# Attention projections of a decoder layer as three rounded passes over split weights and rows, on eight cores

## The chip, the cores and the metric

The kernel runs on all 8 cores of one Trainium2 chip. Each core takes 2 of the 16 sequences and nothing is exchanged between cores. The metric is the device time of the slowest core, in microseconds (us). Cores 0 to 3 are one die, cores 4 to 7 the other.

## The reference

One decoder layer over `x` (16 sequences of 56 rows, 256 wide) and a context of 1500 rows per sequence:

```python
# self attention, 16 heads of 128, on layernorm(x)
q, k, v = (einsum('bpd,hde->bphe', h, W) + b for W, b in (Q, K, V))   # d = 256, h*e = 2048
q, k = rotary(q), rotary(k)
s = where(causal, q @ k / sqrt(128), 0)
w = sign(s) * exp(abs(s) - max(abs(s)));  w = w / (sum(abs(w)) + 1e-6)
x = x + (w @ v) @ W_O + b_O
# cross attention block: fp8-rounded projections of layernorm(x) (q, qx, k, v), attention over x itself,
# attention of qx over the 1500 context rows (keys and values from w_kv_x, keys layer-normed), wproj of both
x = x + block(layernorm(x), ctx)
# mixture of 16 experts, 4 chosen, clamped swiglu
x = x + moe(rmsnorm(x))
```

Everything is float32, so each matmul of importance is done either in plain fp32 or as three passes over operands split into a rounded part (`_hi`, type fp32r) and the rest (`_lo`).

## The kernel before

A core holds 112 rows (2 sequences of 56). The program has four phases, each with one function per engine: `attention_phase`, `cross_phase`, `context_phase`, `expert_phase`. Within a phase, every engine walks the same list of steps (`attention_order`, `cross_order`, `context_order`), sorted by hand-written times (`A_...`, `X_...`, `C_...` constants), and takes from it the steps that have work for it. So an engine does its steps in a fixed order and waits at each for semaphores. SyncE (SP) issues nearly all DMAs from its own lists (`attention_loads` and so on), also in order, with a wait where a buffer must be free. ScalarE issues three DMAs at its very start: half 0 of the context key weights, the first context part, half 1 of the key weights (L457 to L459).

Attention phase, the parts that the change and the prediction touch:

- `turn_x`: PE transposes the layer-normed rows, ScalarE copies them out as `xT` (L463).
- `project` c (12 chunks, the order q, k, v for each of 4 quads of heads): 112 rows by 512 columns, `xT` against the loaded weight chunk `w` (512 KB, ring of `NW` = 4), two fp32 matmuls (L634, two records each), then one fp32r matmul that adds the bias (L638). It waits for the weights' DMA (`weights_there`). The result lies in one of two PSUM buffers `pj`.
- after a q or k chunk: ScalarE `copy` (L473), GpSimd and VectorE `rotate` (L534, L535, L578), VectorE `rotated` (L586), PE `turn`, ScalarE `turn_read`; after a v chunk ScalarE `values`.
- the heads of a quad: score, mask, sign, exp, sum, weigh, turn_w, mix, out, add.
- woven in between are units of the context keys: `key_centre`, `key_hi`, `key_lo` make the split key weights (four quarters, L556 to L562 on VectorE, L466 on ScalarE); each `k_project` unit is six fp32r matmuls of 512 columns (L222), followed by `k_square` on ScalarE (L180) and `k_sums` on VectorE (L206). 24 of the 48 units are in this phase, 24 in the cross phase. `ctx_hi`, `ctx_lo` split the context parts (L173, and L187 on GpSimd).

Cross phase: a layer norm, `source` steps that quantise the rows (L104 to L108 on VectorE), 12 `project` chunks in plain fp32 (L972), the same kind of chains. Context phase: scores against the context keys (L1410), softmax, transposes (L1418), `mix` (L1432), and at its end the output projection, whose 16 weight parts are loaded into a ring of six buffers (L1216), split by ScalarE (`p_hi`, L1286) and by GpSimd and VectorE in turns (`p_lo`, L1196) and used by PE (L1458). Loading part c waits for `p_lo` of part c - 6. `mixture` (L1274) copies the mix out for `out` (L1443), and `quantise` (L1374, L104 to L108) follows.

## Time and profile before

| | |
|---|---|
| three runs | 401.93, 403.76, 404.19 us; median 403.76 |
| the profiled execution | 402.9 us, of which the slowest core's span is 401.1 us |
| PE busy | 371.6 us, 93% of the span |
| VectorE (DVE) busy | 245.6 us, 61% |
| ScalarE (ACT) busy | 226.8 us, 57% |
| GpSimd (POOL) busy | 141.7 us, 35% |
| DMA | 53.21 MB, mean 133 GB/s |

The profile is that of the slowest core of one execution. Matmuls are pipelined: the time that one record takes is longer than the time until the next one starts, so the distance between starts is what a matmul costs on PE. The other engines' records overlap a little in the same way.

### The profile page before, as it was taken

How to read it: one execution, taken by the hardware profiler on the slowest of the kernel's cores; microseconds unless marked ns; L12 is line 12 of the kernel's file. 1: busy time of each engine (PE TensorE's matmuls, PEld its weight loads, DVE VectorE, ACT ScalarE, POOL GpSimd, SP SyncE). 2: the span in 40 equal slices, each digit the busy share in tenths (PEclk: the TensorE clock that was granted, in tenths of full speed). 3: DMA queues.
4: the chain of work that ended last, by engine and by line, in shares of the span. 5: the costliest groups of instructions: out<-in, count | busy, mean ns of one | idle time of the engine just before them, and what ended most of it. 6: DMA issues, size and time to landing. Idle time of an engine off the chain costs nothing.

```text
span 401.1 us, 5894 instructions; the slowest of 8 cores (395.6 to 401.1 us)
## 1 busy us (share of the span) xinstructions
PE 371.6 (93%) x2009; PEld 299.1 (75%) x2009; DVE 245.6 (61%) x564; ACT 226.8 (57%) x452; POOL 141.7 (35%) x129
## 2 busy tenths in 40 slices
PE   4697999998999998988899999998999999889997
PEld 4355766886766775677679999997999988757775
DVE  1873746653684677872554465338336475799994
ACT  1253676543757776561878567356546664546642
POOL 2232458648356453571103021003110154534430
PEclk9599999999999999998999999999999999998999
DMA  6938171650564320016586514134452038999500
GB/s 128 320 91 210 61 232 31 187 180 0 126 156 139 132 98 6 12 68 146 129 204 171 148 45 149 45 77 117 116 137 99 26 107 249 333 302 337 180 1 13
DMA packets 21133, 53.21 MB, mean 133 GB/s; under 512 B 2816, under 2 KB 7888, under 8 KB 20976
## 3 DMA queue, kind: packets, MB, share of 16 engines
q1 hardware_dynamic: 20288, 51.53, 44.4%
q10 hardware_dynamic: 816, 1.30, 1.6%
q8 instruction: 17, 0.28, 0.3%
q14 instruction: 12, 0.10, 0.1%
HBM read 52.62 MB, written 0.21 MB: 132 GB/s over the span
## 4 chain that ended last, share of the span: by engine, by line
PE 65%; DVE 16%; DMA 6%; ACT 6%; issue 4%; POOL 2%; SPq 1%; DVEq 0%; POOLq 0%; ACTq 0%
PE banks L1432 15%; PE banks L222 11%; PE banks L1410 10%; PE banks L1679 4%; PE banks L1418 4%; PE banks L634 3%; PE banks L972 3%; PE banks L1693 3%; DMA a_b_raw<-attn_b_dram 2%; DMA w<-w_dram 2%; PE banks L669 2%; ACT c_P L1248 2%; DMA inv_dev<-deviation_rows 1%; DVE c_P L1349 1%; DVE kss L206 1%
## 5 line engine op out<-in xcount | busy, mean ns | idle before, releaser
L1364 DVE TENSOR_TENSOR PT_lo<-banks,PT_hi 125x512 fp32r<-125x512 f32 x42 | 27.7, 685 | 38.0 <-ACT PT_hi L1261 37.9
L1261 ACT ACTIVATE PT_hi<-banks 125x512 fp32r<-125x512 f32 x42 | 23.8, 596 | 37.9 <-PE banks L1418 37.9
L1432 PE MATMUL banks<-PT_hi,c_c_hi 125*128 125x256 f32 (+1 forms) x144 | 44.3, 308 | 0.2 <-issue 0.2
L1432 PE MATMUL banks<-PT_lo,c_c_hi 125*128 125x256 f32 (+1 forms) x144 | 43.3, 301 | 0.0
L1432 PE MATMUL banks<-PT_hi,c_c_lo 125*128 125x256 f32 (+1 forms) x144 | 43.3, 300 | 0.0
L1320 POOL TENSOR_TENSOR c_c_lo<-sq,c_c_hi 125x768 fp32r<-125x768 f32 x8 | 14.9, 1871 | 78.3 <-ACT c_c_hi L1294 78.3
L180 ACT ACTIVATE sq<-banks 125x512 f32<-125x512 f32 x48 | 28.8, 599 | 23.0 <-PE banks L222 22.8
L206 DVE TENSOR_REDUCE kss<-sq 125x4 f32<-125x512 f32 x48 | 32.4, 681 | 14.2 <-ACT sq L180 13.9
L198 POOL TENSOR_TENSOR krs<-kss,mhalf 125x16 f32<-125x16 f32 x12 | 35.4, 2948 | 1.0
L1410 PE MATMUL banks<-cT_hi,q_hi 128*128 128x500 f32 x84 | 35.0, 416 | 0.6 <-ACT rows L237 0.6
L1410 PE MATMUL banks<-cT_hi,q_lo 128*128 128x500 f32 x84 | 33.5, 399 | 0.0
L1410 PE MATMUL banks<-cT_lo,q_hi 128*128 128x500 f32 x84 | 33.3, 396 | 0.0
L634 PE MATMUL banks<-w,a_xT 128*112 128x512 f32 x48 | 24.6, 639 | 6.1 <-DMA w<-w_dram 6.1
L1255 ACT ACTIVATE c_P<-c_P,c_rsum 128x500 f32<-128x500 f32 x42 | 28.5, 704 | 2.5 <-DVE c_rsum L1359 2.5
L1248 ACT ACTIVATE c_P<-c_P,c_ebias 128x1500 f32<-128x1500 f32 x14 | 21.7, 1549 | 13.7 <-DVE c_ebias L1355 13.7
L1418 PE MATMUL banks<-ident,c_P 128*125 128x128 f32 x168 | 24.2, 278 | 4.6 <-ACT c_P L1255 3.4
L1349 DVE CUSTOM_DVE_ANT_0 c_P<-banks,inv_dev 128x1500 f32<-128x1500 f32 x12 | 20.6, 1719 | 12.1 <-PE banks L1410 12.1
L1418 PEld LDWEIGHTS banks<-ident,c_P 128*125 128x125 f32 x168 | 22.0, 187 | 8.0 <-ACT c_P L1255 6.4
L1432 PEld LDWEIGHTS banks<-PT_hi,c_c_hi 125*128 125x128 f32 x144 | 27.2, 189 | 0.7 <-issue 0.4
L1432 PEld LDWEIGHTS banks<-PT_lo,c_c_hi 125*128 125x128 f32 x144 | 27.3, 189 | 0.5
L1432 PEld LDWEIGHTS banks<-PT_hi,c_c_lo 125*128 125x128 f32 x144 | 27.3, 189 | 0.0
L972 PE MATMUL banks<-w,b_xq 128*112 128x512 f32 x48 | 22.6, 594 | 0.7 <-ACT tok L840 0.7
(300 smaller groups left out, 929.5 us busy)
## 6 DMA issues: line engine op xcount, KB each, us to landing
w<-w_dram SPq DMA_DIRECT2D x24, 512.0 KB, 6.3
d_w_raw<-w_dram SPq DMA_DIRECT2D x8, 512.0 KB, 10.3
d_w<-w_dram SPq DMA_DIRECT2D x15, 256.0 KB, 11.1
stageT<-ctxT_dram SPq DMA_DIRECT2D x14, 250.0 KB, 6.0
sq<-ctx_dram SPq DMA_DIRECT2D x8, 375.0 KB
stageT<-proj_w_dram SPq DMA_DIRECT2D x9, 256.0 KB, 5.5
...
```

The costliest lines, as they stand in the source:

```text
L180: act.activation(k.sq[u % 4], k.p_keys[u % 2][0:TT_C], ACT.Square, scale=float(D) ** -0.5).then_inc(k.k_squared, 1)
L198: pool.tensor_tensor(out, sums, half, ALU.pow).then_inc(k.k_powed, 1)
L206: dve.tensor_reduce(out, k.sq[u % 4], AX_X, ALU.add).then_inc(k.k_summed, 1)
L222: ins = pe.matmul(k.p_keys[u % 2][0:TT_C].rearrange("p g e -> p (g e)"), x[:, kc, t0:t0 + TT_C], w[:, kc, half * CH:(half + 1) * CH], star ...
L634: pe.matmul(k.pj[n % 2], xT[:, kc, :], k.w[n % NW][:, kc, :], start=kc == 0, stop=False)
L972: ins = pe.matmul(k.pj[n % 2], xq[:, X_SOURCE[kind], kc, :], k.w[(NA + n) % NW][:, kc, :], start=kc == 0, stop=kc == KC - 1)
L1248: act.activation(P[i % 2][:], P[i % 2][:], ACT.Exp, scale=SCALE, bias=ebias[:, i % 2:i % 2 + 1], accum_out=esum[:, i % 4:i % 4 + 1]).then_ ...
L1255: act.mul(at, at, rsum[:, i % 4:i % 4 + 1]).then_inc(scaled, 1)
L1364: dve.tensor_tensor(k.PT_lo[0:TT_C, at[0], at[1], :], turned_at(i, r), k.PT_hi[0:TT_C, at[0], at[1], :].bitcast(F32), ALU.subtract).then_i ...
L1410: ins = pe.matmul(scores(i)[:, t, :], x[:, kc, b, m * QR:(m + 1) * QR], c[:, kc, :], start=n == 0, stop=n == len(terms) - 1)
L1418: ins = pe.transpose(turned_at(i, r)[:, a, :], P[i % 2][:, j * TT_C:(j + 1) * TT_C], k.ident[:])
L1432: ins = pe.matmul(mixed_at(n, kc), c[:, j, kc * 128:(kc + 1) * 128], p[0:TT_C, slots(n), j, :], start=j == 0 and t == 0, stop=j == NT_C - ...
```

## The change

The 12 `project` chunks of the attention phase no longer run as two plain fp32 matmuls. ScalarE writes a rounded copy of each weight chunk (`weights_hi`, into a ring of three buffers that lie in `q_lo`, unused in this phase), VectorE writes the rest over the loaded chunk (`weights_lo`). The rows are split in the same way: ScalarE writes `x_hi` where it wrote `xT`, VectorE writes `x_lo`. A chunk is then six fp32r matmuls and the bias one. PE waits for `weights_hi` and `weights_lo` instead of for the DMA. The key weights and the first context part stay on ScalarE's queue. The step times of all phases have other values, and with them the order of steps on every engine and of loads on SP.

```diff
-def weights_there(pe, k, c):
-    pe.wait_ge(k.w_loaded[c % NW], 16 * (c // NW + 1))
+def weights_there(eng, k, c):
+    eng.wait_ge(k.w_loaded[c % NW], 16 * (c // NW + 1))
+def weights_hi(act, k, c):
+    weights_there(act, k, c)
+    wait(act, k.projected, c - 2)
+    act.activation(k.w_hi(c), k.w[c % NW][:], ACT.Copy).then_inc(k.w_hi_done, 1)
+def weights_lo(dve, k, c):
+    dve.wait_ge(k.w_hi_done, c + 1)
+    dve.tensor_tensor(k.w_lo[c % NW][:], k.w[c % NW][:], k.w_hi(c).bitcast(F32), ALU.subtract).then_inc(k.w_lo_done, 1)
...
-A_UNIT_PARTS = ((14, 0.39, 12.18), (10, 12.44, 15.89))
+A_SPLITS = ((12, -0.87, 11.88),)
+A_SPLIT_LAG = 0.5
+A_UNIT_PARTS = ((16, 0.93, 11.71), (8, 11.88, 15.35))
...
-A_CONTEXT = {"key_centre": (-5.8, -5.78, -0.8, 0.42), "key_hi": (-1.67, -0.16, 1.05, 1.59), "key_lo": (-1.81, -1.66, 1.27, 2.86)}
+A_CONTEXT = {"key_centre": (-8.82, -8.72, -0.3, -0.0), "key_hi": (-1.19, -0.24, 1.22, 1.6), "key_lo": (-4.22, -2.97, 1.84, 2.62)}
...
-A_FIRST_LOADS = {"x": -13.15, "biases": -7.48, "tables": -5.62, "vectors": 0.45, "out_bias": 0.64}
-A_FIRST_WEIGHTS = (-10.29, -4.52, -2.59, -0.21)
-A_WEIGHT_LEAD = 3.4
-A_PART_LOADS = (-5.06, -3.44, -2.82, -0.62, 0.24, 5.25, 8.32, 10.5, 14.48)
+A_FIRST_LOADS = {"x": -7.73, "biases": -8.08, "tables": -3.88, "vectors": -3.84, "out_bias": -1.7}
+A_FIRST_WEIGHTS = (-9.09, -3.86, -3.07, -1.03)
+A_WEIGHT_LEAD = 3.96
+A_PART_LOADS = (-6.04, -3.55, -3.05, -1.79, 0.11, 2.65, 7.33, 11.18, 14.12)
...
+    for c, at in enumerate(spread(*A_SPLITS)):
+        steps += [(at, "weights_hi", c), (at + A_SPLIT_LAG, "weights_lo", c)]
...
-                    act.activation(xT[:], k.tp[:, 0:KC, :], ACT.Copy).then_inc(x_copied, 1)
+                    act.activation(x_hi[:], k.tp[:, 0:KC, :], ACT.Copy).then_inc(x_hi_done, 1)
+                if step == "weights_hi":
+                    weights_hi(act, k, n)
...
+                if step == "turn_x":
+                    dve.wait_ge(x_hi_done, 1)
+                    dve.tensor_tensor(x_lo[:], k.tp[:, 0:KC, :], x_hi[:].bitcast(F32), ALU.subtract).then_inc(x_lo_done, 1)
...
+                if step == "weights_lo":
+                    weights_lo(dve, k, n)
...
-                        pe.wait_ge(x_copied, 1)
-                    weights_there(pe, k, n)
+                        pe.wait_ge(x_hi_done, 1)
+                    pe.wait_ge(k.w_hi_done, n + 1)
...
-                        pe.matmul(k.pj[n % 2], xT[:, kc, :], k.w[n % NW][:, kc, :], start=kc == 0, stop=False)
+                        pe.matmul(k.pj[n % 2], x_hi[:, kc, :], k.w_hi(n)[:, kc, :], start=kc == 0, stop=False)
+                    if n == 0:
+                        pe.wait_ge(x_lo_done, 1)
+                    for kc in range(KC):
+                        pe.matmul(k.pj[n % 2], x_lo[:, kc, :], k.w_hi(n)[:, kc, :], start=False, stop=False)
+                    pe.wait_ge(k.w_lo_done, n + 1)
+                    for kc in range(KC):
+                        pe.matmul(k.pj[n % 2], x_hi[:, kc, :], k.w_lo[n % NW][:, kc, :], start=False, stop=False)
...
-X_UNIT_PARTS = ((8, -12.1, -1.75), (16, -1.66, 10.44))
+X_UNIT_PARTS = ((7, -12.31, -5.22), (17, -0.6, 10.38))
...
-C_MIX = (2.37, 2.31, 1.32, 1.41, 1.39, 1.9)
-C_GROUP_LAGS = {"mixture": 1.58, "out": 2.31, "quantise": 2.22}
-C_SPLIT = ((4, 13.23, 14.89), (10, 15.37, 17.44), (2, 17.79, 19.23))
-C_PROJECT = ((5, 14.98, 17.13), (11, 19.6, 20.78))
+C_MIX = (2.41, 2.44, 1.39, 1.37, 1.93, 2.53)
+C_GROUP_LAGS = {"mixture": 1.41, "out": 2.12, "quantise": 3.27}
+C_SPLIT = ((4, 14.31, 14.82), (10, 15.02, 16.3), (2, 18.82, 23.93))
+C_PROJECT = ((5, 16.73, 17.58), (11, 19.02, 19.99))
```

What the new numbers do to the orders, sorted out by hand:

- SP's first loads were x, w0, biases, tables, w1, context 1, context 2, w2, out, context 3, w3, context 4, vectors, w4. They become w0, biases, x, tables, w1, vectors, context 1, w2, context 2, out, context 3, out bias, w3, w4, context 4.
- ScalarE's first steps become turn_x, ctx_hi 0, key_hi 0, weights_hi 0, key_hi 1, weights_hi 1, copy 0, ctx_hi 1, key_hi 2, weights_hi 2, copy 1, key_hi 3.
- VectorE's first steps become key_centre 0, key_centre 1, key_lo 0, turn_x, key_lo 1, weights_lo 0, key_centre 2, key_centre 3, weights_lo 1, rotate 0, rotated 0, weights_lo 2, key_lo 2, rotate 1, key_lo 3, rotated 1, weights_lo 3.
- In the cross phase PE does 8 key units ahead of the first `project` where it did 11, and VectorE does one `k_sums` between the first `source_q` and the first `stats` where it did three.
- At the end of the context phase ScalarE splits parts 0 to 13 of the output projection after its last `hi` and ahead of `mixture` 5; it split parts 0 to 3 between the steps of the last chunk and parts 10 to 15 behind `mixture` 5.

## Rows read from the trace of the kernel before

**Rows 1.** Span and granted clock: slowest core, another, their die.

```profile
core 0: 401.1 us, clock 0.979
core 1: 396.8 us, clock 0.983
die 0 (median of its cores): 396.8 us, clock 0.985
```

**Rows 2.** Waits of PE on core 0: total us, times, longest.

```profile
PE banks L634 <- DMA w<-w_dram: 6.1, 2, 3.4
```

**Rows 3.** Busy time by stage: length, PE, PEld, DVE, ACT, POOL, clock, DMA.

```profile
10.00:20.00 10.00, 6.69 (x12) 3.25 (x13) 8.18 (x14) 2.46 (x5) 2.60 (x3) 0.59 1.01 320
...
36.50:70.40 33.90, 33.81 (x157) 22.83 (x158) 18.93 (x41) 21.44 (x47) 18.80 (x17) 1.00 0.40 135
...
100.00:182.00 82.00, 77.59 (x377) 55.85 (x376) 57.98 (x195) 56.02 (x148) 41.52 (x42) 1.00 0.32 90
```

**Rows 4.** Chain that ended last: start us, us, what.

```profile
2.21 9.23 DMA a_b_raw<-attn_b_dram
...
28.00 8.54 DMA w<-w_dram
36.59 1.97 PE banks L634 x4
...
41.02 1.72 PE banks L634 x4
42.97 1.38 PE banks L222 x6
...
48.51 0.78 PE banks L650 x8
...
97.04 1.98 PE banks L669 x8
```

**Rows 5.** Order of time, start of the span: start us, us, instruction.

```profile
3.36 0.43 DVE L282 BATCH_NORM_STATS2 a_stats<-x 112x6 f32<-112x256 f32 x1 [3.36 <-DMA x<-x_dram]
...
5.12 0.41 DVE L277 TENSOR_SCALAR a_xn<-x,a_rstd,a_shift 112x256 f32<-112x256 f32 x1
...
6.10 0.36 ACT L463 ACTIVATE a_xT<-banks 128x224 f32<-128x224 f32 x1 [2.14 <-PE banks L619]
...
14.17 0.69 DVE L558 TENSOR_TENSOR spare<-spare,a_w_mean 128x512 f32<-128x512 f32 x1
...
14.89 0.63 ACT L466 ACTIVATE wk_hi<-spare 128x512 fp32r<-128x512 f32 x1 [2.02 <-DVE spare L558]
...
15.69 0.69 DVE L558 TENSOR_TENSOR spare<-spare,a_w_mean 128x512 f32<-128x512 f32 x1
```

**Rows 6.** Instructions of one line: duration ns min/median/max, first and last start.

```profile
L128 ACT ACTIVATE PT_hi<-d_w_raw x6: 1040/1049/1053, 355.2 to 385.4; 128x1024 fp32r<-128x1024 f32 x6
...
L1614 DVE TENSOR_TENSOR d_x_lo<-d_xT,d_x_hi x1: 384/384/384, 350.9 to 350.9; 128x224 fp32r<-128x224 f32 x1
...
L562 DVE TENSOR_TENSOR wk_lo<-spare,wk_hi x4: 683/688/1331, 16.3 to 24.7; 128x512 fp32r<-128x512 f32 x4
...
L534 POOL TENSOR_TENSOR spare<-spare,tables x8: 737/1244/1258, 17.7 to 69.8; 112x256 f32<-112x256 f32 x8
...
L535 POOL TENSOR_TENSOR spare<-spare,tables x8: 730/737/746, 18.4 to 70.5; 112x256 f32<-112x256 f32 x8
```

**Rows 7.** The chain in the cross phase, the last `k_sums` ahead of the statistics.

```profile
115.90 0.69 DVE kss L206
```

**Rows 8.** Order of time, end of the context phase, ScalarE and VectorE.

```profile
330.18 0.63 ACT L1286 ACTIVATE PT_hi<-c_stage 128x512 fp32r<-128x512 f32 x1 [2.65 <-DMA c_stage<-proj_w_dram]
334.22 0.66 ACT L1274 ACTIVATE c_UT<-banks 128x256 f32<-128x256 f32 x2 [3.40 <-PE banks L1432]
...
344.26 0.48 DVE L1395 SCALAR_TENSOR_TENSOR x<-banks,c_osc,x 112x256 f32<-112x256 f32 x1 [0.82 <-PE banks L1459]
```

**Rows 9.** The loads of the projection parts (L1216), from request to landing.

```profile
DMA to landing us min/median/max: 2.6/5.6/6.7
```

More of the change, by code:

```diff
@@ L312, in in_order @@
     return [(name, n) for time, name, n in sorted(steps, key=lambda step: step[0])]
[L317 to L334 removed]
+A_VALUES = 1.42
+A_CHUNK_LAGS = {"copy": 0.49, "rotate": 1.45, "rotated": 1.75, "turn": 1.73, "turn_read": 2.28}
+A_SPLITS = ((12, -0.87, 11.88),)
+A_SPLIT_LAG = 0.5
+A_HEAD_LAGS = {"score": 2.25, "mask": 3.74, "sign": 4.39, "exp": 4.88, "sum": 5.24, "weigh": 6.12, "turn_w": 5.35, "turn_w_read": 6.35, "mix": 7.88, "mix_read": 9.27, "out": 9.68, "add": 11.11}
+A_UNIT_LAGS = {"k_project": -0.12, "k_square": 0.9, "k_sums": 1.92}
+A_UNIT_PARTS = ((16, 0.93, 11.71), (8, 11.88, 15.35))
+A_POWER_LAG = 4.2
+A_CONTEXT = {"key_centre": (-8.82, -8.72, -0.3, -0.0), "key_hi": (-1.19, -0.24, 1.22, 1.6), "key_lo": (-4.22, -2.97, 1.84, 2.62)}
+A_SCALES = 6.4
+A_PART_LAGS = {"ctx_hi": -2.99, "ctx_lo": 0.07}
+A_TURN_KEYS = {"keys_turn": 5.17, "keys_turn_read": 6.28}
+A_FIRST_LOADS = {"x": -7.73, "biases": -8.08, "tables": -3.88, "vectors": -3.84, "out_bias": -1.7}
+A_FIRST_WEIGHTS = (-9.09, -3.86, -3.07, -1.03)
+A_KEY_LOADS = (-7.25, -3.85)
+A_WEIGHT_LEAD = 3.96
+A_OUT_LOADS = (-2.63, 8.88, 14.05, 19.15)
+A_PART_LOADS = (-6.04, -3.55, -3.05, -1.79, 0.11, 2.65, 7.33, 11.18, 14.12)
 def spread(*parts):
@@ L388, in attention_phase @@
         ve, shift, rstd = sb("ve", [T2, 1]), sb("shift", [T2, 1]), sb("rstd", [T2, 1])
-        xn, xT = sb("xn", [T2, C]), sb("xT", [128, KC, T2])
+        xn, x_hi, x_lo = sb("xn", [T2, C]), sb("x_hi", [128, KC, T2], F32R), sb("x_lo", [128, KC, T2], F32R)
         b_raw, b_r = sb("b_raw", [HOT, CH]), k.q_lo[0:HOT].rearrange("p k b s -> p (k b s)")[:, 0:CH]
@@ L1765, in decoder_layer @@
         k.b_loaded, k.b_ready, k.hot_done, k.loaded = (sig(name) for name in ("b_loaded", "b_ready", "hot_done", "loaded"))
+        k.w_hi_done, k.w_lo_done = sig("weights_hi_done"), sig("weights_lo_done")
         k.projected, k.q_lo_done = sig("projected"), sig("q_lo_done")
@@ L1830, in decoder_layer @@
                 k.in_scale, k.in_rec = sb(heads, "in_scale", [128, 4, KC]), sb(heads, "in_rec", [128, 4, KC])
-                k.w = ring(heads, "w", NW, [128, KC, CH])
+                k.w, k.w_lo = [], []
+                for j in range(NW):
+                    start["w"] = -(-nc.sbuf_base // 32) * 32
+                    k.w += [sb(heads, f"w{j}", [128, KC, CH])]
+                    k.w_lo += [nc.alloc_sbuf_tensor_at(f"w_lo{j}", [128, KC, CH], F32R, offset=start["w"])]
+                hi_in_q = [k.q_lo[:].rearrange("p k b s -> p (k b s)")[:, CH + j * KC * CH:CH + (j + 1) * KC * CH] for j in range(3)]
+                k.w_hi = lambda c: hi_in_q[c % 3].rearrange("p (k n) -> p k n", k=KC)
                 k.wkT = sb(heads, "wkT", [128, G, KC, 128])
```

67 lines of the change are left out of this document (29 added, 38 removed).

## The prediction

> **What bounds the kernel now.** I read the spans of all cores first, because the time is that of the slowest. Core 0 needs 401.1 us where the median of its die is 396.8 [rows 1]. So the reader should ask of every term whether it acts on core 0 alone or on all cores. The waits of PE come next: on core 0 it waits 6.1 us for weights, in two waits, the longer 3.4 [rows 2], so the other 2.7. The chain of waits places them: the first is the start, the second is chunk 4, whose weights were requested at 28.00 and came 8.54 us later, at 36.54 [rows 4]. SP had stood in front of the load of context part 4 until a buffer was free, and the weights were queued behind it. After that the chain is matmul upon matmul, and the table by stages says so too: from 36.5 to 70.4 us PE is busy 33.8 of 33.9, VectorE 18.9 (56%), ScalarE 21.4 (63%) [rows 3]. In that stretch a saving on PE is a saving of time as long as the helpers keep up. The start is different. From 10 to 20 us the granted clock is 0.59, mostly the lower of its two levels (1.2 GHz), after PE had idled; VectorE is busy 8.2 of 10 us, PE 6.7 [rows 3]; and what starts VectorE is the landing of the biases at 11.44 (2.21 + 9.23 [rows 4]).
>
> **What a chunk costs on PE.** The four records of a chunk's two fp32 matmuls take 1.72 us in the chain, the six fp32r matmuls of a key unit, of the same 512 columns, take 1.38 [rows 4]. A chunk therefore saves 0.34 us at full clock, 12 chunks 4.1, and the 8 chunks from chunk 4 on 2.7.
>
> **What is added.** Each chunk adds a 128x1024 copy on ScalarE; the same shape takes 1.05 us elsewhere [rows 6]. It adds a 128x1024 subtraction on VectorE, which the trace has only at 128x512, 0.69 us [rows 6]. I take 1.2, between 1.05 (no faster than ScalarE) and 1.38 (twice the half). In all 12.6 us of ScalarE and 14.4 of VectorE, plus 0.38 for `x_lo` [rows 6]. In the PE-bound stretch, 8 chunks put 8.4 on ScalarE and 9.6 on VectorE; two more key units now lie in it and add about 1.2 to each. That makes 31.0 and 29.7 us of work in a stretch of 33.9 - 2.7 + 2 x 1.38 = 34.0 us, 91% and 87%. It fits, with 3 and 4 us to spare, so the work itself costs nothing; if the slack were gone, each further microsecond would be one of time. In-order queues at 90% seldom fit perfectly. ScalarE's new step also waits for a DMA, and copies, squares and exponentials stand behind it. I take 0.8 us of PE waits, between 0 and 4.
>
> **The start.** The first row load goes from first to third on SP's queue. Today x is first and its statistics begin at 3.36 [rows 5]; the biases, behind x and w0, come at 11.44 [rows 4]. In the new order x has w0 and the biases in front, about the bytes that the biases have in front now, so I take 11.4 for x, between 5 (it passes w0) and 12.5. From the landing to the end of the layer norm are 2.2 us (3.36 to 5.53) and to the end of ScalarE's copy 3.1 (6.46) [rows 5]. So VectorE comes to the bias copy at 13.6 and not at 11.46, 2.1 us later. From there to the first quarter of the key weights are 3.4 us today (to 14.89 [rows 5]): key_hi 0 begins at 17.0 and ends at 17.7, and weights_hi 0 ends at 18.7. VectorE in the meantime does key_centre 1 (1.5, as from 14.86 to 16.38 [rows 5]), key_lo 0 (0.7), `x_lo` (0.4), key_lo 1 (0.7) and weights_lo 0 (1.2), to 21.6. PE ends chunk 0 near 23. Its queue is idle or at half clock there, so this does not add up one for one. What counts is when it can begin chunk 4. VectorE still has to do, up to weights_lo 2, two centrings (3.8: one like that, one of 2.3 beside GpSimd), two splits (2.4) and one rotation in two parts (1.3): 29.1. Behind it come the two last key_lo and a rotation (2.7, to 31.8); PE's turn 1 (0.4), key unit 3 (1.4), chunk 3 with its bias (1.6), score 0 (0.8) and key unit 4 (1.4 [rows 4]) are then 5.6 us, so chunk 4 begins at 37.4. Its weights are no longer late: w4 is now ahead of context part 4 and is requested when chunk 0 is done, near 23; even 8.5 us bring it to 31.5. Today chunk 4 begins at 36.59 [rows 4], 2.7 us of that being the late weights. The start therefore loses 0.8 us: what the removed wait gives, the later start takes, and a little more.
>
> **Cross phase.** Its orders are new, its work is not. Three `k_sums` of 0.69 us, of which the last is shown, stand in the chain ahead of the first statistics [rows 7], and two leave: 1.4 us less. Against this PE has three key units fewer (4.2 us) to fill the time before the first chunk, which moves forward by 1.4 to 2.8 only; it will idle for some 1.4. Those units can fill later gaps: in this phase PE is idle 4.4 of 82 us [rows 3]. I take -0.8, between -3 (all present gaps filled, the new one stays) and +1.4 (none filled).
>
> **End of the context phase.** This is the edit that I distrust. Parts 0 to 13 are now split before `mixture` 5, which today starts at 334.2 the moment PE has finished [rows 8]. Part 12 may be loaded only when part 6 is split, and part 6 only when part 0 is: two rounds of landing, now starting near 324, because the splits follow the last `hi`. ScalarE already waits 2.65 us for one of these parts [rows 8]; they take 2.6 to 6.7 us to land, 5.6 in the median [rows 9]. With 2.6 the second round is over by 334 and, as one split leaves VectorE's work behind the last quantisation, the residual (344.26 today [rows 8]) gains 1.2. With 5.6 `mixture` 5 waits to 339 and the residual loses 2.8, the rest of its 5 us going on behind PE's other chunks. I take +0.6, nearer the middle.
>
> **Sum.** Start +0.8, chunks -2.7, their waits +0.8, cross -0.8, end +0.6: -1.3 us. From the profiled execution's 402.9 this gives 401.6. That execution was 0.9 under the median of the runs, so on the scale of the median 403.8 it is 402.5.
>
> **A rule that speaks against it.** The second input of `weights_lo` may collide with GpSimd. The trace shows such a thing: of two equal halves of the rotation, L535 always takes 0.74 us and L534 a median of 1.24, and one VectorE subtraction of key weights, run beside a GpSimd instruction, took 1.33 for 0.69 [rows 6]. By the Trainium skill, SBUF — State Buffer, section Who interferes with whom, a VectorE instruction with two SBUF inputs and a GpSimd instruction that reads SBUF exclude each other for their whole length; by that rule the trace agrees, and the rival below is what would follow.
>
> **Rivals.**
>
> 1. *The helpers fall behind (slower).* Each of the 12 subtractions meets a rotation or a context split on GpSimd and one of the two is held 0.6 us, the excess seen above. That is 7 us, most of it in the chain copy, rotate, turn that PE follows. VectorE has 4 us of slack, but not where the holds fall; I let 4 through: 406.5. For it: L534's excess now, without these subtractions. Against it: GpSimd is busy 18.8 of 33.9 us [rows 3], so many will miss. Its point: 5.3 us held in all, 0.44 per chunk, would take the slack and the 1.3 of the forecast. Chance 0.15.
> 2. *x comes early.* It lands near 5 in spite of w0; the bias copy starts at 11.4 as now and the start gains 2.4: 400.1. Against it: the biases' 9.2 us behind w0 [rows 4]. Chance 0.12.
> 3. *Second round of parts late.* The end costs 2.8: 404.7. Chance 0.15.
> 4. *The orders fit better than I see.* The cross phase fills its gaps and ScalarE never waits: -3: 399.5. Chance 0.15.
> 5. *The wait for weights moves but stays.* ScalarE stands before weights 4 or 7 on the core with slow transfers, with everything behind it; 2.7 us come back: 405.2. w7 is again behind a context load. Chance 0.08.
> 6. *My forecast*, 402.5, own range 401 to 404.5. Chance 0.35.
>
> **Range and chances.** From rivals 2 and 4 together with the low side of my own to rival 1: 399 to 407, one tenth left out at each end. No change can be told within 0.5%, 401.7 to 405.8. Faster: rivals 2 and 4 and a third of my own, 0.39. Same: more than half of my own, half of 3 and 5, 0.32. Slower: rival 1, the other half of 3 and 5, a remainder: 0.29.
>
> **What would show it.** On the changed kernel x should land near 11.4 and the first L282 instruction start there; if it starts before 8, the start is wrong. PE should wait for no weights' DMA at chunk 4, which begins near 37.4; the key weights' VectorE steps should be in the chain before it. A chunk's passes should start 1.38 us apart from first to bias. `weights_lo` should take 1.1 to 1.4 us, and above 1.6 in the mean rival 1 holds. The attention phase's last `out`, which ends near 99.0 today on core 0 [rows 4], should end near 97.9; on core 1, which has no 2.7 us wait today, it should end later than now, since it pays for the start and gets no wait back. The difference between core 0 and its die should shrink from 4.3 us. `mixture` 5 tells of the end: whether ScalarE waits before it for part 12 or 13. I am wrong in kind if PE shows waits for ScalarE or VectorE of more than 2 us in total between chunk 4 and the last `out`.

## The result, and the profile after

The changed kernel takes 407.37 us (median of 12 runs, 404.69 at the lowest), the kernel before 402.85 in the runs beside it; the ratio is 1.0148, 95% interval 1.0122 to 1.0174. It is slower by about 6 us. I had forecast 402.5, a gain of 1.3 us, so the sign is wrong. (Every ratio leaves out the executions in which one die was slowed down, here 432 us and more; the medians of the others are 406.9 and 401.1 us.)

The spans of the profiled execution, which took 404.69 us:

```profile
core 0: 402.7 us, clock 0.992
core 2: 402.8 us, clock 0.991
die 0 (median of its cores): 401.8 us, clock 0.991
```

Against [rows 1] core 0 grows by 1.6 us only, its die by 5.0. As forecast, the gap between core 0 and its die has closed; it closed because the others came up, not because core 0 went down.

To place this I read from both traces, on every core, the start of a few marks: VectorE's first statistics (x has landed), the first projection matmul, the bias matmul of chunk 4, the last `out` matmul of attention, the first context score, and the start of the last closing instruction (L1655 before, L1686 after). Medians over the eight cores, in us:

| | x there | first projection | chunk 4 | last `out` | from it to first score | from there to the end mark |
|---|---|---|---|---|---|---|
| before | 3.1 | 10.4 | 35.3 | 96.0 | 83.2 | 214.9 |
| after | 10.6 | 18.2 | 40.1 | 100.6 | 85.1 | 212.9 |

So attention loses 4.6 us and cross 1.9, and context with what follows gains 2.0. All that attention loses is lost at chunk 4 (4.8); from chunk 4 to the last `out` it is 60.7 us before and 60.1 after, although 8 chunks are cheaper there and the same 19 key units lie in it. On core 0 alone chunk 4's bias goes from 38.0 to 40.0.

Between 22 and 34 us the chain of what ended last, here on core 1 (start, us, what), shows who sets the pace before chunk 4:

```profile
22.73 1.78 DVE w_lo L278
24.51 1.16 DVE tok L602
...
25.69 0.69 DVE tok L610
26.38 1.14 DVE w_lo L278
27.52 0.60 DVE wk_lo L586
28.12 1.38 DVE tok L602
...
29.91 0.68 DVE wk_lo L586
30.59 1.58 DVE tok L610
...
32.22 0.60 PE banks L675 x4
32.82 1.41 PE banks L222 x6
34.23 0.46 PE banks L658 x2
34.69 0.47 PE banks L662 x2
35.16 0.47 PE banks L665 x2
35.63 0.23 PE banks L669
```

It is VectorE from one instruction to the next, and several take far longer than the 0.69 and 1.22 us they need (L602 1.38, L610 1.58, L278 1.78). PE follows only at 32.2. The last lines show a chunk: 0.46 + 0.47 + 0.47 and the bias, where the plain one had 1.72 and the bias [rows 4].

The groups of the attention phase on core 0 (busy us, mean ns; then idle time before them) and, in order of time, one such meeting on core 0:

```profile
L278 DVE TENSOR_TENSOR w_lo<-w,q_lo 128x1024 fp32r<-128x1024 f32 x12 | 16.0, 1331 | 4.0 <-ACT q_lo L272 4.0
L187 POOL TENSOR_TENSOR cT_lo<-stageT,cT_hi 128x500 fp32r<-128x500 f32 x6 | 10.7, 1775 | 2.4 <-ACT cT_hi L173 2.4
L602 DVE TENSOR_TENSOR tok<-spare,tables 112x512 f32<-112x512 f32 x8 | 10.0, 1253 | 0.0
L553 POOL TENSOR_TENSOR spare<-spare,tables 112x256 f32<-112x256 f32 x8 | 9.6, 1195 | 19.8 <-ACT spare L492 19.8
L610 DVE TENSOR_TENSOR tok<-tok,spare 112x512 f32<-112x512 f32 x8 | 6.8, 852 | 0.1
```

```profile
26.90 2.50 POOL L553 TENSOR_TENSOR spare<-spare,tables 112x256 f32<-112x256 f32 x1 [1.12 <-ACT spare L492]
26.97 1.22 DVE L278 TENSOR_TENSOR w_lo<-w,q_lo 128x1024 fp32r<-128x1024 f32 x1
...
28.71 1.96 DVE L602 TENSOR_TENSOR tok<-spare,tables 112x512 f32<-112x512 f32 x1
29.37 0.74 POOL L554 TENSOR_TENSOR spare<-spare,tables 112x256 f32<-112x256 f32 x1
30.08 2.20 POOL L187 TENSOR_TENSOR cT_lo<-stageT,cT_hi 128x500 fp32r<-128x500 f32 x1
```

L553 needs 0.75 us and takes 2.50 beside `weights_lo`; then L602, which needs 0.69, takes 1.96 beside L553's end and L554. Each engine holds the other in turn. With 1.21 us for L278 and 0.69 for the other two, VectorE loses 1.4 + 4.5 + 1.3 = 7.2 us in attention. In the kernel before, its rotations and `key_lo` (L578, L586, L562) have means of 0.69, 0.73 and 0.85 us, a loss of 1.0 us in all.

The stages of core 0 (length, then busy us of PE, PEld, DVE, ACT, POOL), up to chunk 4, from there to chunk 11 and to the last `out`, and the cross phase in three pieces:

```profile
0.00:40.00 40.00, 26.05 (x107) 19.99 (x108) 27.70 (x41) 15.63 (x25) 13.38 (x18) 1.00 0.68 176
40.00:76.80 36.80, 35.78 (x192) 28.47 (x191) 32.71 (x53) 29.70 (x58) 26.24 (x21) 1.00 0.46 144
76.80:100.50 23.70, 21.96 (x118) 17.68 (x117) 12.40 (x26) 11.43 (x24) 15.82 (x11) 1.00 0.32 89
```

```profile
100.50:114.60 14.10, 12.53 (x53) 8.85 (x51) 8.21 (x20) 8.54 (x23) 5.61 (x6) 1.00 0.26 64
114.60:170.60 56.00, 55.03 (x256) 37.64 (x257) 40.16 (x154) 37.74 (x106) 28.64 (x32) 1.00 0.33 102
170.60:185.50 14.90, 12.03 (x75) 10.12 (x73) 8.85 (x25) 9.16 (x21) 7.53 (x6) 1.00 0.14 52
```

From chunk 4 to chunk 11 PE is busy 35.8 of 36.8 us, VectorE 89% and ScalarE 81%, for 56% and 63% before [rows 3]. In the cross phase PE idles 1.6, 1.0 and 2.9 us.

### The profile page after: what moved, and what is told of

Same layout as the page of the kernel before. It is cut to its first block, busy times and chain, and to the rows that moved or that the text cites. A ratio compares the mean times of both kernels' runs of the same rounds, so it can differ in the third digit from the quotient of the medians.

```text
span 402.8 us, 5977 instructions; the slowest of 8 cores (398.4 to 402.8 us)
## 1 busy us (share of the span) xinstructions
PE 368.3 (91%) x2033; PEld 303.0 (75%) x2033; DVE 262.4 (65%) x577; ACT 238.1 (59%) x464; POOL 152.1 (38%) x129
## 4 chain that ended last, share of the span: by engine, by line
PE 67%; DVE 15%; ACT 7%; DMA 4%; issue 4%; POOL 3%; SPq 0%; DVEq 0%; ACTq 0%; POOLq 0%
PE banks L1463 14%; PE banks L1441 12%; PE banks L222 11%; PE banks L1449 4%; PE banks L1710 4%; PE banks L1003 4%; PE banks L1724 3%; DMA x<-x_dram 2%; ACT c_P L1279 2%; DMA w<-w_dram 2%; DVE w_lo L278 2%; PE banks L700 1%; PE banks L1474 1%; PE banks L1698 1%; ACT tok L871 1%
## 5 line engine op out<-in xcount | busy, mean ns | idle before, releaser
L180 ACT ACTIVATE sq<-banks 125x512 f32<-125x512 f32 x48 | 28.6, 597 | 13.2 <-PE banks L222 13.2
L1441 PE MATMUL banks<-cT_hi,q_hi 128*128 128x500 f32 x84 | 35.3, 420 | 0.6 <-ACT rows L237 0.6
L1463 PEld LDWEIGHTS banks<-PT_lo,c_c_hi 125*128 125x128 f32 x144 | 27.4, 190 | 0.6
L222 PE MATMUL banks<-wk_hi,PT_hi 128*125 128x512 f32 x48 | 22.4, 466 | 0.4 <-ACT sq L180 0.3
## 6 DMA issues: line engine op xcount, KB each, us to landing
d_w_raw<-w_dram SPq DMA_DIRECT2D x8, 512.0 KB, 10.8
d_w<-w_dram SPq DMA_DIRECT2D x15, 256.0 KB, 10.8
```

Of the source, the lines that this page charges most:

```text
L180: act.activation(k.sq[u % 4], k.p_keys[u % 2][0:TT_C], ACT.Square, scale=float(D) ** -0.5).then_inc(k.k_squared, 1)
L222: ins = pe.matmul(k.p_keys[u % 2][0:TT_C].rearrange("p g e -> p (g e)"), x[:, kc, t0:t0 + TT_C], w[:, kc, half * CH:(half + 1) * CH], star ...
L1441: ins = pe.matmul(scores(i)[:, t, :], x[:, kc, b, m * QR:(m + 1) * QR], c[:, kc, :], start=n == 0, stop=n == len(terms) - 1)
L1463: ins = pe.matmul(mixed_at(n, kc), c[:, j, kc * 128:(kc + 1) * 128], p[0:TT_C, slots(n), j, :], start=j == 0 and t == 0, stop=j == NT_C - ...
```

## Experiments

All kernels below were timed beside the kernel before. The table gives for each the same marks as above (medians over the cores of its profiled execution) and the ratio of its time to that of the kernel before.

| | x | first proj. | chunk 4 | last `out` | to score | to end | ratio (95%) |
|---|---|---|---|---|---|---|---|
| changed kernel | 10.6 | 18.2 | 40.1 | 100.6 | 85.1 | 212.9 | 1.0148 (1.0122 to 1.0174) |
| e1 x first | 3.0 | 16.2 | 38.2 | 98.3 | 85.1 | 212.9 | 1.0069 (1.0040 to 1.0099) |
| e2 old later orders | 11.3 | 18.9 | 41.5 | 102.2 | 83.2 | 216.5 | 1.0146 (1.0101 to 1.0191) |
| e3 GpSimd writes | 11.4 | 18.9 | 38.6 | 98.1 | 85.1 | 212.2 | 1.0053 (1.0023 to 1.0083) |
| e4 keys on SP | 5.9 | 13.8 | 36.4 | 97.3 | 85.1 | 213.7 | 1.0030 (1.0001 to 1.0059) |
| e5 passes alone | 3.1 | 15.2 | 41.1 | 110.7 | 83.2 | 215.5 | 1.0379 (1.0344 to 1.0414) |
| e6 orders alone | 11.0 | 15.8 | 38.9 | 100.2 | 85.1 | 213.4 | 1.0128 (1.0095 to 1.0162) |
| e8 three mends | 3.1 | 13.2 | 36.0 | 96.4 | 83.2 | 212.8 | 0.9984 (0.9957 to 1.0011) |
| e9 long writes | 11.8 | 19.4 | 39.2 | 97.8 | 85.1 | 213.9 | 1.0033 (1.0004 to 1.0061) |
| e10 plain, long writes | 11.2 | 16.0 | 35.6 | 96.8 | 85.1 | 214.4 | 1.0043 (1.0013 to 1.0073) |
| e11 rotate from PSUM | 11.4 | 19.0 | 39.9 | 99.7 | 85.1 | 212.4 | 1.0080 (1.0046 to 1.0114) |
| e12 keys first | 3.0 | 13.9 | 36.5 | 96.9 | 83.2 | 212.9 | 0.9988 (0.9961 to 1.0016) |
| e13 and from PSUM | 2.8 | 13.5 | 34.8 | 94.5 | 83.2 | 213.0 | 0.9922 (0.9894 to 0.9950) |
| e14 e13, plain | 2.9 | 10.9 | 33.0 | 94.2 | 83.2 | 214.0 | 0.9901 (0.9865 to 0.9937) |
| e15 e13, split first | 3.0 | 14.5 | 35.8 | 95.2 | 83.2 | 212.8 | 0.9900 (0.9872 to 0.9929) |
| e16 cross units | 11.8 | 19.3 | 41.4 | 101.8 | 87.6 | 213.2 | 1.0214 (1.0169 to 1.0259) |

The stretch from the last `out` to the first score varies by 0.1 us between cores and kernels of the same cross orders (e16 apart), so it reads finely. The start varies by 1 to 2 us with the landings.

**e1: x first on SP.**

```diff
-A_FIRST_LOADS = {"x": -7.73, ...
+A_FIRST_LOADS = {"x": -13.15, ...
```

> The changed kernel with the row load first on SyncE's queue again, all else equal. Theory A (the late rows cost the start): x lands before 6 us, the bias copy on VectorE begins near 11.5 instead of 14.1, the attention phase's last output step moves from 101 to about 98.5 on the slowest core, and the time falls by 2 to 3 us, to 404.5 to 405.5. Theory B (VectorE and GpSimd hold each other, and the full queues of the helpers set the pace): the earlier start is eaten in the queues between chunk 4 and the last chunk, and less than 1 us of it is left, 406.5 to 407.5.

404.37 us: 0.8% of the 1.5% is gone, a little more than theory A said. But x lands 7.6 us earlier and chunk 4 comes only 1.8 earlier. On core 0 VectorE is done with the layer norm at 5.7 and then waits for the biases, and ScalarE for its first context part:

```profile
3.51 0.43 DVE L295 BATCH_NORM_STATS2 a_stats<-x 112x6 f32<-112x256 f32 x1 [3.51 <-DMA x<-x_dram]
...
12.37 0.43 DVE L568 CAST q_lo<-a_b_raw 128x512 fp32r<-128x512 f32 x1 [6.69 <-DMA a_b_raw<-attn_b_dram]
...
12.91 0.62 ACT L173 ACTIVATE cT_hi<-stageT 128x500 fp32r<-128x500 f32 x1 [6.09 <-DMA stageT<-ctxT_dram]
```

On core 6 the biases were there at 8.06, and its chunk 4 came at 34.8 for 39.2 on core 0. The start waits for the last of several transfers, and x first puts the others later: w0, requested first at 0.74 us in the changed kernel and there after 3.3 us on core 0, is requested at 1.19 here and takes 10.1.

**e2: the cross and context phases' step times as before**, all X and C constants.

```diff
-X_VALUES = 0.8
+X_VALUES = 1.42
...
-C_SCORE = (-0.37, 0.1, 0.12)
+C_SCORE = (-0.27, 0.0, 0.07)
...
```

> The changed kernel with the cross phase's and the context phase's step times (X and C constants) as they were before. Theory C (the new cross order costs 1.8 us by the stage marks, the new context order gives some 1.5 to 2.5 back): the two nearly cancel, 406.5 to 408.5, with the first projection of the cross phase to the first context score at 66 to 69 us for 71 now, and from there to the end 214 to 216 us for 213. Rival (the cross phase is longer because of what attention leaves behind, not for its order): the stretch stays at 71 us and the time is 408 to 410.

408.12 us, a ratio as that of the changed kernel. The marks say that this is a sum of two: cross is back at 83.2, so its 1.9 us are due to its new orders and not to what attention leaves behind; context and the rest are at 216.5. Four of its cores reach chunk 4 31.0 us after x and four 29.5, as all do in the changed kernel; the four late ones have a stretch at the lower granted clock in front of it (see e10).

**e3 and e9: GpSimd's rotation as writes.** e3 has one write for each multiplication, e9 two, so that GpSimd takes as long as its multiplications need. Both leave the sine part of the rotary embedding out. The edit of e9:

```diff
-pool.tensor_tensor(dst[:, :, :, 0], src[:, :, :, 1], nsin, ALU.mult)
-pool.tensor_tensor(dst[:, :, :, 1], src[:, :, :, 0], sin, ALU.mult).then_inc(crossed_done, 1)
+link(pool.memset(dst[:, :, :, 0], 0.0))
+link(pool.memset(dst[:, :, :, 1], 0.0))
+link(pool.memset(dst[:, :, :, 0], 0.0))
+pool.memset(dst[:, :, :, 1], 0.0).then_inc(crossed_done, 1)
```

> The changed kernel with GpSimd's two multiplications of the rotation replaced by writes of zero into the same places; the sine part of the rotary embedding is left out. These writes read nothing. Theory B (holds between VectorE and GpSimd): the means of the weights subtraction, of VectorE's two rotation steps and of the sum of the helpers fall to 1.22, 0.69 and 0.69 us, 6 us of holds go, and the attention phase ends 1.5 to 3 us earlier: 404.5 to 406. Rival (the volume of work in VectorE's and ScalarE's order, holds are hidden): the attention phase ends within 0.7 us of where it does now, 406.5 to 407.5. The writes may also be shorter than the multiplications, which helps only if GpSimd is late itself.

> As the run with GpSimd's rotation replaced by writes, but with four linked writes for two, so that GpSimd takes about 1.5 us for a chunk as its multiplications do when nothing holds them (0.75 and 0.74 us at least), instead of 0.6; the sine part of the rotary embedding is left out. Theory B (the holds cost, not GpSimd's own time): the attention phase stays some 2.5 us shorter than in the changed kernel (first projection to last output 79 to 80 us for 82.1), 403 to 405. Rival (the gain of the short writes came from their shortness): the stretch is back at 81.5 to 82 us, 405.5 to 407.5.

403.73 and 402.76 us, both a little under what theory B gave. From the first projection to the last `out` the changed kernel takes 82.0 us, e3 79.2 and e9 78.4. The groups of e9 on core 0:

```profile
L278 DVE TENSOR_TENSOR w_lo<-w,q_lo 128x1024 fp32r<-128x1024 f32 x12 | 15.3, 1271 | 4.7 <-ACT q_lo L272 4.7
L604 DVE TENSOR_TENSOR tok<-spare,tables 112x512 f32<-112x512 f32 x8 | 7.1, 887 | 0.0
L612 DVE TENSOR_TENSOR tok<-tok,spare 112x512 f32<-112x512 f32 x8 | 6.2, 777 | 0.1
...
L553 POOL MEMSET spare<- 112x256 f32 x8 | 2.7, 337 | 23.3 <-ACT spare L492 23.3
```

Four writes of 0.34 us, each begun about 0.39 after the one before, make 1.5 us for a chunk, what two unheld multiplications take (0.75 + 0.74), and the gain is not smaller than with the short writes. So it is not GpSimd's own time but the holds that cost 3.7 us, counted from the landing of x to the last `out` (89.6 and 85.9, table under e10). The mean of L604, 0.89, is still above 0.69; L187 still reads, and in e10 below the same step took 1.65 us beside it.

**e4: keys and first context part issued by SP**, at the times that the step list gives them.

```diff
-act.dma_start(wk_half(wk_raw, 0), wk_half(k.d_ctx_wk, 0)).then_inc(wk_loaded[0], 16)
-keys.load(act, 0)
-act.dma_start(wk_half(wk_raw, 1), wk_half(k.d_ctx_wk, 1)).then_inc(wk_loaded[1], 16)
...
+if step == "keys":
+    sp.dma_start(wk_half(wk_raw, n), wk_half(k.d_ctx_wk, n)).then_inc(wk_loaded[n], 16)
-if step == "context" and n > 0:
+if step == "context":
```

> The changed kernel with the two halves of the key weights and the first context part issued by SyncE at their times in its list (behind w0, the biases and x; the second half behind tables and w1), and nothing issued by ScalarE. Theory A (the rows are late because 1.25 MB issued by ScalarE share the DMA engines with w0, the biases and x): x lands at 6 to 8 us instead of 9 to 11.7, the key weights' first half near 12, and the start gains 1 to 3 us: 404.5 to 406.5. Rival (x is late because it stands behind w0 and the biases on its own queue, and the key weights come later now): x at 9 us or later, key weights later, 407 to 410.

402.57 us, less than theory A had. x lands at 5.9 though it is still third on its queue, and the biases are ready at 8.2 on core 0, behind the same w0. The first key weights land later, on core 0 at 10.8 us for 8.4 in the changed kernel, but there VectorE, busy with x, came to them only at 13.96; here it waits for them:

```profile
5.90 0.43 DVE L295 BATCH_NORM_STATS2 a_stats<-x 112x6 f32<-112x256 f32 x1 [5.90 <-DMA x<-x_dram]
...
8.22 0.43 DVE L567 CAST q_lo<-a_b_raw 128x512 fp32r<-128x512 f32 x1
...
10.84 0.69 DVE L577 TENSOR_REDUCE a_w_mean<-spare 128x4 f32<-128x512 f32 x1 [1.48 <-DMA spare<-ctx_wk_dram]
```

Of all single edits with the full computation this is the largest: 1.2% of the time.

**e5 and e6: passes alone, orders alone.** e5 is the changed kernel with every step time of before and the splits at their new times; e6 has all new step times and the plain projection.

```diff
-A_VALUES = 1.42
+A_VALUES = 1.27
...
```

```diff
-pe.wait_ge(k.w_hi_done, n + 1)
+weights_there(pe, k, n)
...
-pe.matmul(k.pj[n % 2], x_hi[:, kc, :], k.w_hi(n)[:, kc, :], start=kc == 0, stop=False)
...
+pe.matmul(k.pj[n % 2], xT[:, kc, :], k.w[n % NW][:, kc, :], start=kc == 0, stop=False)
```

> The three passes alone: the changed kernel with every step time of the kernel before, in all phases, and only the weights' splits put in at the changed kernel's times. The cross and context phases should take what they took before (83.2 us from the last attention output to the first context score, 215 from there to the end). Theory B (the helpers' queues and their holds cost more than the passes save): first projection to last output of attention takes 85.8 us before and 82.1 in the changed kernel; with the old orders the splits stand in queues not arranged for them, 84 to 88 us, the start at 14 to 16 us, and the time is 404 to 409. Rival (the passes by themselves are a gain and only the new orders cost): 399 to 402.

> The new orders alone: all step times of the changed kernel, but the attention projections as two plain fp32 matmuls from the loaded chunk, with neither split. Theory A (late rows, one start for both): x lands at 10 to 11.5 us and the start is as late as in the changed kernel, less the 1.04 us of the weights' copy; the chunks cost 1.72 us each; the cross phase takes 85.1 us; together 404 to 408, so the splits themselves are no loss. Rival (the splits and the holds they bring are the loss): without them 401 to 403.

e5 takes 417.04 us, outside what I gave it: in the old orders the splits bring the last `out` 15 us later. Part of that is TensorE's clock. On core 1 PE idles 4.45 us until VectorE's rotation of the next chunk is done, and the stretch from 43.5 to 50.3 us is then granted 0.50; all eight cores have such stretches between 31 and 53 us. e6 takes 406.49: the new orders by themselves cost nearly all that the change costs, and the passes and splits add about 0.2%, which the two intervals don't tell from nothing. That holds for the new orders only; in the old ones the passes cost 3.8%. And VectorE is held in e6 too, with no split in it, 5.2 us on core 0 by the same count as the 7.2 above; in order of time there:

```profile
22.97 0.85 POOL L551 TENSOR_TENSOR spare<-spare,tables 112x256 f32<-112x256 f32 x1 [1.82 <-ACT spare L490]
23.14 1.93 DVE L595 TENSOR_TENSOR tok<-spare,tables 112x512 f32<-112x512 f32 x1
...
24.48 1.60 POOL L187 TENSOR_TENSOR cT_lo<-stageT,cT_hi 128x500 fp32r<-128x500 f32 x1
25.10 1.53 DVE L603 TENSOR_TENSOR tok<-tok,spare 112x512 f32<-112x512 f32 x1
```

**e10: e6 with the long writes**, the edits of e6 and e9 together.

> The plain fp32 projections under the changed kernel's orders, as in the run of the orders alone, and GpSimd's rotation as four linked writes (the sine part of the rotary embedding is left out). With the holds gone in both, this and the run of long writes with three passes differ by the passes and splits alone. From the landing of x to the last attention output the three passes took 86.0 us there. If 0.34 us a chunk on PE is right and VectorE and ScalarE keep up once nothing holds them, the plain chunks take 88.5 to 89.5 us, no less than 2.5 more; the time is 405.5 to 407. Rival (the splits eat the saving by their own work, holds or not): 86 to 87.5 us and 403 to 405.

402.87 us, and the rival's side: x to last `out` takes 85.7 us. With the changed kernel's orders there are now four kernels, passes or plain, held or not. From the landing of x (medians of each core's own difference):

| | x to chunk 4 | chunk 4 to 11 | x to last `out` |
|---|---|---|---|
| plain, held (e6) | 28.5 | 37.7 | 89.8 |
| passes, held (changed kernel) | 29.5 | 36.5 | 89.6 |
| plain, free (e10) | 24.4 | 37.7 | 85.7 |
| passes, free (e9) | 27.4 | 35.4 | 85.9 |

The two free rows: from chunk 4 to 11 the passes save 2.3 us, 0.33 for each of 7 chunks, and 2.7 to the last `out`; ahead of chunk 4 they cost 3.0. The held rows: freeing gives the plain kernel 4.1 and the one with passes 3.7 at the last `out`; in the stretch from chunk 4 to 11 the holds cost the passes 1.1 at the median (1.5 on core 0, 36.9 for 35.4) and the plain kernel nothing.

"Free" means the rotation alone: GpSimd's context split (L187) still reads and still holds, and VectorE loses some 3 to 4 us to it in both free kernels. And the 4.1 us of the plain kernel are not all VectorE's time. A hold reaches PE as an idle stretch, and behind it the clock falls. On core 1, PE in e6, then two rows of e6's stages (length, busy PE, PEld, DVE, ACT, POOL, clock, DMA) and PE in e10:

```profile
25.49 0.61 PE L661 MATMUL banks<-ident,tok 112*128 112x112 f32 x4 [2.97 <-DVE tok L603]
25.93 3.12 PE L651 MATMUL banks<-w,a_xT 128*112 128x512 f32 x4
```

```profile
26.00:28.00 2.00, 2.00 (x6) 0.67 (x5) 2.00 (x5) 1.03 (x2) 0.00 (x0) 0.61 0.94 329
28.00:30.00 2.00, 2.00 (x5) 1.23 (x4) 1.03 (x2) 0.00 (x0) 0.00 (x0) 0.54 0.14 57
```

```profile
22.71 0.60 PE L663 MATMUL banks<-ident,tok 112*128 112x112 f32 x4 [0.52 <-DVE tok L605]
23.15 1.88 PE L653 MATMUL banks<-w,a_xT 128*112 128x512 f32 x4
```

The same four matmuls take 3.12 us for 1.88. Six of e6's eight cores have this second stretch at the lower clock and reach chunk 4 28.5 us after x; the two without it take 27.1 (core 0, where PE idled 3.03 us and kept its clock) and 25.9 (core 4, idle 1.37 us). So about 1.5 of the 4.1 us come through the clock. The changed kernel and e9 have no such stretch there on any core, which is most of why the passes seem to cost only 1.0 ahead of chunk 4 in the held rows and 3.0 in the free ones.

**e8: e4, e1 and the old cross orders together.** The X constants are those of before.

> Three things at once on the changed kernel: the key weights and the first context part issued by SyncE, x first in its list, and the cross phase's step times as before. By the stage marks the cross phase gives back 1.8 us (83.3 for 85.1 from the last attention output to the first context score), the keys' move some 4 and x first 0 to 1 more: first projection at 13 us or earlier, 399.5 to 401.5, faster than both kernels. Rival (an earlier start is lost again in the attention phase or at the end of the context phase): 402 to 404.

401.60 us, as the kernel before and not faster: x first adds 0.8 us at the last `out` to what e4 gives (96.4 for 97.3), and cross is back at 83.2. The 399.5 to 401.5 that I gave it were just missed.

**e11: VectorE's first rotation step from PSUM.**

```diff
-biased[i % 2].rearrange("p (h e) -> p h e", h=HC),
+k.pj[n % 2].rearrange("p (h e) -> p h e", h=HC),
...
 pe.wait_ge(biased_done, rope_n(old) + 1)
+pe.wait_ge(cosined, rope_n(old) + 1)
```

> The changed kernel with VectorE's first rotation step reading the projection from PSUM and not ScalarE's copy of it in SBUF, so that it has one SBUF operand for two; PE waits for it before it overwrites the buffer. Theory B (two VectorE operands in SBUF beside a GpSimd instruction are what holds): this step falls from a mean of 1.18 to about 0.7 us and GpSimd's halves from 1.22 and 0.93 to near 0.8; first projection to last output 80 to 81.3 us for 82.1, the time 404.5 to 406.5. Rival (the hold comes from something else, or the buffer kept longer costs as much): the step stays above 1 us, or the stretch is 82 us or more, 407 or more.

404.55 us, first projection to last `out` 80.3. On core 0:

```profile
L187 POOL TENSOR_TENSOR cT_lo<-stageT,cT_hi 128x500 fp32r<-128x500 f32 x6 | 9.0, 1492 | 2.4 <-ACT cT_hi L173 2.4
L553 POOL TENSOR_TENSOR spare<-spare,tables 112x256 f32<-112x256 f32 x8 | 8.2, 1029 | 22.0 <-ACT spare L492 22.0
...
L602 DVE TENSOR_TENSOR tok<-banks,tables 112x512 f32<-112x512 f32 x8 | 5.4, 679 | 0.0
```

The same multiplication, 1.25 us from SBUF, takes 0.68 with one operand in PSUM, and GpSimd's two lines come down with it (1.78 to 1.49 and 1.20 to 1.03). VectorE's other steps are held a little more than before (L278 1.37 for 1.33, L610 0.92 for 0.85). By the Trainium skill, SBUF — State Buffer, section Who interferes with whom, a VectorE instruction with at most one SBUF input, outside its two-port modes, does not contend with GpSimd, and one with two does only where GpSimd reads SBUF. The traces agree: this step takes 0.68 us in e11, and in e9 `weights_lo` takes 1.21 to 1.23 us beside GpSimd's writes.

**e12 and e13: the first half of the key weights and the biases ahead of w0**, on e8, and this with e11's edit.

```diff
-A_KEY_LOADS = (-7.25, -3.85)
+A_KEY_LOADS = (-10.0, -3.85)
-"biases": -8.08
+"biases": -9.5
```

> The run with all three mends (SyncE issues the keys, x first, old cross orders), and now the first half of the key weights and the biases ahead of the first weight chunk. In that run VectorE is through the layer norm near 6 us and waits for biases and key weights till about 11, and the first projection starts at 13.2 us. If that wait sets the pace of the attention phase, the key weights land 2 us earlier and the last output moves from 96.4 to 94.5 to 95.5: 399.5 to 401. Rival (w0 is later by as much, or the queues between absorb it): 401 to 402.5.

> The same and VectorE's first rotation step from PSUM. If the two effects add up, another 1 to 1.5 us less than the run before it: 398.5 to 400, faster than both kernels by 0.3 to 0.6%. Rival (they overlap): within 0.5 us of it.

e12 is 400.86 us: nothing gained on e8, the last `out` at 96.9 for 96.4. e13 is 398.01, faster than before by 0.8% and than the changed kernel by 2.2% (0.9922 / 1.0148). The PSUM operand gives 2.4 us at the last `out` here (94.5 for 96.9); in e11, counted from the landing of x, it gave 1.7 (87.9 for 89.6).

**e14: e13 with plain projections.** The edit is that of e6.

> The fastest version so far (the keys issued by SyncE and first in its list behind x, old cross orders, rotation from PSUM) with plain fp32 projections in the place of the three passes. If the passes' saving behind chunk 4 (2.3 us) is still given back ahead of it (3.0 us), this is as fast as the version with passes, 397.5 to 399, and the change as such is worth nothing. Rival (with the start mended the split cost is hidden): 400 to 401.5, the last output at 96 to 97 us for 94.5.

397.94 us. Chunk 4 comes 1.8 us sooner than in e13 and the last `out` 0.2 sooner. The first expectation holds: the passes bring nothing even here.

**e15: the first chunk's splits ahead of the key weights'**, on e13.

```diff
-A_SPLITS = ((12, -0.87, 11.88),)
+A_SPLITS = ((1, -1.8, -1.8), (11, 0.19, 11.88))
-"key_lo": (-4.22, -2.97, 1.84, 2.62)
+"key_lo": (-1.0, -0.8, 1.84, 2.62)
```

> The fastest version so far with the first chunk's two splits ahead of key_hi 0 and 1 on ScalarE and of key_lo 0 and 1 on VectorE. Theory D (the first chunk waits for its splits behind the key weights, and that delay passes on): the first projection moves from 13.5 to about 12 us after the start, and the last output by 0.5 to 1.5 us to 93 to 94; 396.5 to 397.7. Rival (VectorE's volume ahead of chunk 4, the same in any order, sets it): chunk 4 and the last output stay within 0.4 us, 397.7 to 398.5.

398.02 us; chunk 4 is 1.0 later, not sooner. Theory D falls. On core 2 the first projection starts at 14.7 us, when `weights_hi` 0 is done behind `ctx_hi` 0, whose part has come at 13.0, so the place among the key splits wasn't what held it; in this run the landing was also later.

**e16: of the cross phase only the units' times as before.**

```diff
-X_UNIT_PARTS = ((7, -12.31, -5.22), (17, -0.6, 10.38))
+X_UNIT_PARTS = ((8, -12.1, -1.75), (16, -1.66, 10.44))
```

> The changed kernel with the times of the key units of the cross phase, and these alone, as before (8 and 16 in two stretches instead of 7 and 17). If the moved units are the cause of the 1.8 us, the stretch from the last attention output to the first context score is 83.2 to 83.8 us, and the time is 405.0 to 406.5. Rival (another step time of the cross phase is the cause): 84.7 us or more, and no change to the 407.4.

410.91 us, more than either theory had: from the last `out` to the first projection, to the last one and to the first score 18.4 + 50.7 + 18.0 us, for 15.9 + 53.0 + 14.4 in the old orders and 14.2 + 56.0 + 15.0 in the new. The old unit times fit the old chunk times and not the new ones. The stretch is 85.9 us on core 6, which has none of it at the lower clock, and 89.8 on core 3, which is granted 0.50 from 178.7 to 188.9 us; so some of the loss is the clock again, but not all. Which step of the new cross orders costs the 1.9 us stays open.

## Why the prediction was wrong

**A chunk on PE: right.** 0.34 us a chunk forecast, 0.33 measured between the two free kernels.

**The start, the step that failed most: +0.8 forecast, +2.0 on core 0 and +4.8 at the median core.** Its first half was right to 0.5 us: on core 2, the slowest, x at 11.73 (11.4 forecast), `weights_hi` 0 to 19.15 (18.7), `weights_lo` 0 to 21.71 (21.6). From there I summed VectorE's steps at their unheld durations, and that is where it ran late: chunk 4 began at 39.8 on core 2, at 38.6 on core 0 (its bias less the passes' 1.4), for 37.4. From the landing of x to the start of chunk 4 I had 26.0 us (11.4 to 37.4). Measured are 28.1, and in e9, where GpSimd's rotation holds nobody, 26.0 (the bias at 29.5 and 27.4, less 1.4). So the sum of the steps was right and their durations were not: the holds are the 2.1 us that it lacks. My sentence that a full ScalarE and VectorE cost nothing as long as the sum fits left out that the durations grow with what runs beside them.

**The base.** I set the removed 2.7 us wait [rows 2, 4] against the later start, on core 0. Only cores 0 and 4 had such a wait of any length, 2.7 and 1.3 us (chunk 4's bias at 38.0 and 37.3 there, at 34.4 to 35.5 elsewhere). I had myself written that core 1 would pay for the start and get nothing back; its last `out` moved from 95.1 to 99.1. The executions of the kernel before beside the later experiments have medians of 401.0 to 402.3, under the 402.9 of the profiled one; that the wait is absent in many of them is an inference, since only the one execution has a profile. Without the wait my own start term would have been +3.5 and the whole sum +1.4: slower. At the median core the 4.8 us are my 0.8, 2.7 for the wait that was not there and 2.1 for the holds, less 0.8 because x came at 10.6 and not at 11.4.

**PE's waits from chunk 4 on: 0.8 forecast, 1.5 measured on core 0** (36.9 for 35.4 us from chunk 4 to 11). The size was off, within the bounds that I gave. My sign for being wrong in kind, waits of over 2 us between chunk 4 and the last `out`, was met by a little: PE is idle 1.0 us to chunk 11 and 1.7 behind it.

**Cross phase: -0.8 forecast, +1.9 measured**, and outside my bound of +1.4. That the first chunk would come 1.4 to 2.8 sooner was right (1.7). But the three units moved behind it, 4.1 us, were not absorbed: the stretch to the last projection grew by 3.0 (53.0 to 56.0) and the rest by 0.5. I counted two `k_sums` fewer on VectorE as 1.4 us gained; PE, busy all of the 15.9 us before the first projection in the kernel before, now idles 1.6 of 14.1.

**End of the context phase: +0.6 forecast, -2.1 measured on core 0** with the whole rest (-2.0 at the median). ScalarE does wait for the parts, in small pieces; ScalarE on core 0 (last figure: what it waited):

```profile
330.30 0.63 ACT L1317 ACTIVATE wk_hi<-stageT 128x512 fp32r<-128x512 f32 x1 [0.78 <-DMA stageT<-proj_w_dram]
...
332.97 1.23 ACT L1317 ACTIVATE PT_hi<-c_stage 128x512 fp32r<-128x512 f32 x2 [1.48 <-DMA c_stage<-proj_w_dram]
```

Over the fourteen profiles with the new context orders the stretch has a median between 212.2 and 214.4 us, over the three with the old ones 214.9 to 216.5. Part of the spread is the clock: among cores with one stretch at the lower level behind the first score the medians are 213.0 and 214.7, so 1.7 us are left at equal clock. It was the edit that I distrusted and the only one that pays.

**Rival 1** had nearly the right price, 4 us let through (3.7 measured), and the right pair of engines, and I gave it 0.15. Its mechanism is only half right. It let every subtraction be held or hold its neighbour, but its sign was a mean of the subtractions above 1.6 us; they have 1.33 to 1.40 over the cores. The held ones are mostly the rotations and the context splits, and not for the subtractions alone: at the last `out` the plain kernel in the same orders loses as much (4.1). On core 0 VectorE loses 1.0 us before, 5.2 with the new orders alone and 7.2 with the splits as well; GpSimd's L187, L553 and L554 have means of 1.24, 1.06 and 0.74 before (L187, L534, L535), 1.23, 1.08 and 0.74 with the orders alone, and 1.78, 1.20 and 0.98 with the splits. So most of VectorE's holds come with the orders, which set its rotations beside GpSimd's steps (before, the same L578 took 0.69 us), and GpSimd's come with the splits. No run frees the kernel before of its holds; that they cost it little is read from its durations alone.

**Sum.** Forecast for core 0: -1.3. Measured on it: start and chunks +1.8, cross +1.9, context and rest -2.1, so +1.6; at the median of the cores the end mark moves by 3.8 (medians don't add up exactly: +4.6, +1.9, -2.0). The runs' 6 us are more than either. The profiled execution of the changed kernel is its lowest of 12, and x landed in it at 10.6, in seven other kernels with the same first loads at 11.0 to 11.8; that accounts for about 0.8 us, the rest stays open.

**Where the gain of the change went.** The passes save 2.7 us of PE from chunk 4 on and cost 3.0 ahead of it, where PE waits for VectorE and ScalarE, which have the splits to do on top of the key weights. With start and holds mended the two sides still cancel (e13 and e14). That is shown by three pairs of kernels whose ratios to the kernel before differ by some 0.2% at most: e6 and the changed kernel, e10 and e9, e14 and e13. The loss against the kernel before comes with the orders: the loads at the start, the holds that they bring, part of which reaches PE as a lower clock in e6, and the cross phase. The old orders are no way out either: with them the passes cost 3.8% (e5).
